# Order of VectorE's work and of the halves in a gated attention and mixture-of-experts kernel, and a plane of its own for the last expert

### What does this kernel compute?

```python
x = x + tanh(g_xattn[0]) * xattn(ctx, layernorm(x), mask, g1, b1, g2, b2, Wq, Wkv, Wout)
x = x + tanh(g_ffn[0]) * moe(layernorm(x), gate_w, wi_gate, wi_up, wo)

# xattn: q from the latents; k, v from [context ; latents]
weight = softmax(where(mask, (q * s) @ (k * s).T, -max))       # 64 x 128 per head
out = (weight @ v) @ Wout
# moe
p, idx = top_k(softmax(x @ gate_w.T), 2);  p = p / sum(p)
for k in range(2):                       # each choice has capacity 320 per expert
    pos = cumsum(onehot(idx[:, k])) - 1; valid = pos < 320
    h = silu(disp @ wi_gate.T) * (disp @ wi_up.T)
    out += where(valid, p[:, k] * (h @ wo.T)[idx[:, k], pos], 0)
```

### What was edited?

- VectorE's order in a slot: the mix's remainder, the next unit's row maximum, then the remainder of the transposed probabilities; the copy of `XT` and the latents' remainder move from the front of slot 7 to behind all three.
- Units of a group run over the four sequences for heads 0 to 7 first, then for heads 8 to 15. `out_heads` waits for less, and the last group's first four heads run in its slot 7.
- Some TensorE work of the routing changes its place in the slots.
- The last expert writes its rows to a plane `y_late` of its own, which both choices share and which is zeroed on the chip. It needs a weight plane `wts_late`, and 16 more weighted sums at the end. The loads of `y_tokens` wait for seven experts instead of eight, and the last expert's sends wait no longer for those of the expert before.

```diff
@@ -362,6 +367,9 @@
                 store_x1(n - 2, p)
+                if n == 2:
+                    sp.dma_start(y_late.rearrange("(c p) d -> p c d", p=P),
+                                 empty[:, 0:D].unsqueeze(1).broadcast_to((P, NT, D))).then_inc(late_empty, 16)
@@ -401,19 +409,20 @@
                 load_inputs(e, e % 2)
-            sp.wait_ge(y_sent, 16 * SC * E)
+            sp.wait_ge(y_sent, 16 * SC * (E - 1))
 ...
                         "(c p) d -> p c d", p=P)).then_inc(picked[r], 16)
+            sp.wait_ge(late_sent, 16 * SC)
             for r in range(4):
-                if r < 3:
-                    sp.wait_ge(final_done, r + 1)
-                else:
-                    sp.wait_ge(last_quarter_done, 1)
+                sp.dma_start(late[:, 4 * r:4 * r + 4], y_late[r * 512:(r + 1) * 512, :].rearrange(
+                    "(c p) d -> p c d", p=P)).then_inc(late_in[r], 16)
+            for r in range(4):
+                sp.wait_ge(final_done, 4 * r + 4)
                 sp.dma_start(out_flat[r * 512:(r + 1) * 512, :].rearrange("(c p) d -> p c d", p=P),
-                             final[:, 4 * r:4 * r + 4]).then_inc(stored, 16)
+                             part[:, 4 * r:4 * r + 4]).then_inc(stored, 16)
@@ -528,6 +537,9 @@
                 apart(pool)
+                pool.tensor_tensor(wts_late[:, bass.ds(n * TC, TC), :], wts_g[:],
+                                   onehot[:, :, E - 1].rearrange("p (c k) -> p c k", k=TOP_K), ALU.mult
+                                   ).then_inc(late_kept, 1)
@@ -585,9 +597,14 @@
             def send_rows(e, p, c):
-                pool.indirect_dma_start(y_tokens, bass.IndirectOffsetOnAxis(row_i[:, p, c:c + 1], 0),
-                                        ye[:, p, c], None, bounds_check=TOP_K * N - 1, oob_is_err=False
-                                        ).then_inc(y_sent, 16)
+                if isinstance(e, int) and e == E - 1:
+                    pool.indirect_dma_start(y_late, bass.IndirectOffsetOnAxis(row_i[:, p, c:c + 1], 0),
+                                            ye[:, p, c], None, bounds_check=N - 1, oob_is_err=False
+                                            ).then_inc(late_sent, 16)
+                else:
+                    pool.indirect_dma_start(y_tokens, bass.IndirectOffsetOnAxis(row_i[:, p, c:c + 1], 0),
+                                            ye[:, p, c], None, bounds_check=TOP_K * N - 1, oob_is_err=False
+                                            ).then_inc(y_sent, 16)
@@ -610,16 +627,9 @@
             experts(expert)
-            pool.wait_ge(y_sent, (E - 1) * 16 * SC)
+            pool.wait_ge(late_empty, 16)
 ...
             send_piece(E - 1, 1, 1)
-            for r in range(3):
-                quarter = slice(4 * r, 4 * r + 4)
-                pool.wait_ge(first_part_done, 4 * r + 4)
-                pool.wait_ge(second_part_done, 4 * r + 4)
-                pool.tensor_tensor(final[:, quarter], part[:, quarter], scaled[:, quarter], ALU.add
-                                   ).then_inc(final_done, 1)
@@ -707,6 +717,8 @@
                     u = g * HALVES + i
+                    if tail and i == 3:
+                        copy_xnt(g - 2)
@@ -720,8 +732,6 @@
                         X_round(g + 1, 1 - p)
-                    if tail and i == 2:
-                        copy_xnt(g - 2)
@@ -870,12 +880,12 @@
             def scores(g, p, u, i, early):
-                b, hf = divmod(i, 2)
+                hf, b = divmod(i, GB)
 ...
                     pe.wait_ge(xt_copied, g + 1)
-                if i < 2:
-                    pe.wait_ge(q_copied, g * 8 + 4 * i + 4)
+                if i % GB == 0:
+                    pe.wait_ge(q_copied, g * 8 + i + 4)
@@ -902,13 +912,13 @@
                     pe.wait_ge(px_lo, v)
-                product(px_bank[:], lambda a: X[:, p, a, i // 2], lambda b: probs_t[:, i % 2, b], 512
+                product(px_bank[:], lambda a: X[:, p, a, i % GB], lambda b: probs_t[:, i % 2, b], 512
 ...
                 if h0 == 0:
-                    pe.wait_ge(px_lo, n * HALVES + HALVES - 1)
+                    pe.wait_ge(px_lo, n * HALVES + GB)
@@ -957,6 +967,8 @@
                         pe.wait_ge(wt_copied, 6)
+                    if tail and i == 3:
+                        transpose_xn(g - 2, p)
@@ -970,25 +982,27 @@
                         combine_weights(4 + i)
-                    if tail and i == 3:
-                        route_logits(g - 2)
 ...
                         out_heads(g - 1, 1 - p, *heads[i])
-                    if tail and i == 0:
-                        transpose_y(g - 2)
 ...
                         transpose_probs(u - 1, i - 1, start and i == 1)
-                    if tail and i == 2:
-                        transpose_xn(g - 2, p)
+                    if tail and i == 0:
+                        if more:
+                            pe.wait_ge(xt_copied, g + 2)
+                        transpose_y(g - 2)
+                    if tail and i == 3:
+                        route_logits(g - 2)
 ...
                         transpose_y(g - 1)
+                    if not more and i == 7:
+                        out_heads(g, p, 0, HEADS // 4)
@@ -1020,9 +1034,8 @@
             turn_weights(0)
-            out_heads(NG - 1, 1, 0, 4)
+            out_heads(NG - 1, 1, HEADS // 4, HEADS // 2)
             mix(LAST - 1, NG - 1, 1, HALVES - 1, False)
-            out_heads(NG - 1, 1, 4, HEADS // 2)
@@ -1270,15 +1285,15 @@
                     row_recip(u, i)
-                    if ln and i == 7:
-                        copy_xt(g + 2, p, r_bank)
-                        lat_rest(g + 2, p, r_bank)
 ...
                         px_rest(u - 2, p if i >= 2 else 1 - p, (i - 2) % HALVES)
+                    if not (not more and i == 7):
+                        row_max(u + 1, i + 1, start and i < 1)
 ...
                         probs_rest(u - 1, i - 1)
-                    if not (not more and i == 7):
-                        row_max(u + 1, i + 1, start and i < 1)
+                    if ln and i == 7:
+                        lat_rest(g + 2, p, r_bank)
+                        copy_xt(g + 2, p, r_bank)
@@ -1372,16 +1390,26 @@
             dve.wait_ge(wts_kept, NG + 1)
+            dve.wait_ge(late_kept, NG + 1)
+            dve.tensor_tensor(wt_late[:], wts_late[:, :, 0], wts_late[:, :, 1], ALU.add).then_inc(late_weighed, 1)
 ...
             dve.wait_ge(first_part_done, NT)
-            dve.wait_ge(second_part_done, NT)
-            quarter = slice(NT - 4, NT)
-            dve.tensor_tensor(final[:, quarter], part[:, quarter], scaled[:, quarter], ALU.add
-                              ).then_inc(last_quarter_done, 1)
+            for r in range(4):
+                quarter = slice(4 * r, 4 * r + 4)
+                dve.wait_ge(second_part_done, 4 * r + 4)
+                dve.tensor_tensor(part[:, quarter], part[:, quarter], y_pick[:, 1, quarter], ALU.add
+                                  ).then_inc(both_done, 1)
+            dve.wait_ge(both_done, 4)
+            dve.wait_ge(late_weighed, 1)
+            for r in range(4):
+                dve.wait_ge(late_in[r], 16)
+                for c in range(4 * r, 4 * r + 4):
+                    dve.scalar_tensor_tensor(part[:, c], late[:, c], wt_late[:, c:c + 1], part[:, c],
+                                             ALU.mult, ALU.add).then_inc(final_done, 1)
```

More of the change, by code:

```diff
@@ L77, in flamingo_block @@
         y_tokens = nc.dram_tensor("y_tokens", (TOP_K * N, D), F32).ap()
+        y_late = nc.dram_tensor("y_late", (N, D), F32).ap()
         x1_tokens = nc.dram_tensor("x1_tokens", (N, D), F32).ap()
@@ L138, in flamingo_block @@
         wts_all = sb("wts_all", [P, NT, TOP_K])
+        wts_late = sb("wts_late", [P, NT, TOP_K])
+        wt_late = sb("wt_late", [P, NT])
         row_i = sb("row_i", [P, 2, SC], U32)
@@ L194, in flamingo_block @@
             part = sb("part", [P, NT, D], F32, fourth)
-            scaled = sb("scaled", [P, NT, D], F32, fourth)
-            final = sb("final", [P, NT, D], F32, fourth)
+            late = sb("late", [P, NT, D], F32, fourth)
         sc_bank = [bank("sc0"), bank("sc1")]
@@ L244, in flamingo_block @@
         picked = [sem(f"picked{r}") for r in range(4)]
+        late_empty, late_sent, late_kept = sem("late_empty"), sem("late_sent"), sem("late_kept")
+        late_in = [sem(f"late_in{r}") for r in range(4)]
+        late_weighed = sem("late_weighed")
         first_part_done, second_part_done = sem("first_part_done"), sem("second_part_done")
-        final_done, last_quarter_done, stored = sem("final_done"), sem("last_quarter_done"), sem("stored")
+        both_done, final_done, stored = sem("both_done"), sem("final_done"), sem("stored")
         def apart(eng):
@@ L426, in const @@
                 count[0] += 1
-            for s in (wts_kept, counts_step, y_copied):
+            for s in (wts_kept, late_kept, counts_step, y_copied):
                 pool.sem_inc(s, 1)
@@ L795, in _ @@
```

(8 more changed lines are left out.)

### What does the profiler show before the change?

The page is one execution under the profiler, slowest core; times in us unless marked ns, Lnnn a source line. Parts: engine busy times, 40 slices in busy tenths (PEclk is TensorE's granted clock), DMA queues, the critical chain, the costliest instruction groups (busy, mean ns, idle before and its releaser), DMA issues.

```text
span 451.2 us, 8755 instructions
## 1 busy us (share of the span) xinstructions
PE 383.9 (85%) x2769; PEld 352.9 (78%) x2769; DVE 283.0 (63%) x786; ACT 292.7 (65%) x962; POOL 226.8 (50%) x289
## 2 busy tenths in 40 slices
PE   3699889989999999999999898787799999999600
PEld 3598778978988988989989886686599999998500
DVE  2516766668868778778776667658765555555415
ACT  3268778778788778877787766536665655566313
POOL 5413624525565664754852633625136766666632
PEclk9999999999999999999999999796999999999955
DMA  6992000000130131030030030080511111120054
GB/s 188 225 238 65 24 1 1 25 2 12 37 93 24 33 99 32 15 93 12 12 107 1 25 95 1 24 240 29 163 31 35 36 47 51 57 58 21 24 148 142
DMA packets 44116, 28.95 MB, mean 64 GB/s; under 512 B 2957, under 2 KB 41115, under 8 KB 44080
## 3 DMA queue, kind: packets, MB, share of 16 engines
q1 hardware_dynamic: 41472, 24.30, 20.8%
q0 software_dynamic: 2304, 4.20, 2.8%
q10 hardware_dynamic: 304, 0.01, 0.0%
HBM read 17.46 MB, written 11.57 MB: 64 GB/s over the span
## 4 chain that ended last, share of the span: by engine, by line
DVE 26%; ACT 25%; issue 16%; PE 13%; POOL 9%; DMA 7%; SPq 1%; DVEq 0%; POOLq 0%; ACTq 0%
ACT probs L679 17%; DVE neg_max L1175 9%; DVE px L1129 7%; ACT px L692 6%; DVE probs_t L1129 5%; POOL y_tokens L588 5%; DMA y_tokens<-ye,row_i 4%; PE pxb L805 3%; POOL hid L583 2%; PE q L805 2%; PE yb L805 2%; DMA y_pick<-y_tokens 1%; DMA wkv_sb<-in_L_xattn_Wkv_dram 1%; DVE XT L1141 1%; DVE ye L1342 1%
## 5 line engine op out<-in xcount | busy, mean ns | idle before, releaser
L679 ACT ACTIVATE probs<-sc,neg_max 128x128 f32<-128x128 f32 x256 | 90.5, 366 | 59.2 <-DVE neg_max L1175 59.2
L506 POOL TENSOR_TENSOR probs<-probs,rsums 128x512 f32<-128x512 f32 x64 | 66.6, 1041 | 66.5 <-DVE rsums L1180 66.2
L886 PE MATMUL sc<-XT,q 128*128 128x128 f32 x512 | 67.6, 275 | 0.0
L805 PE MATMUL pxb<-probs_t,X 128*128 128x512 f32 x192 | 58.3, 412 | 7.3 <-DVE probs_t L1129 7.1
L886 PEld LDWEIGHTS sc<-XT,q 128*128 128x128 f32 x512 | 62.2, 192 | 0.7
L805 PE MATMUL q<-lat_t,A 128*128 128x256 f32 x360 | 58.2, 299 | 3.6 <-DVE lat_t L1129 3.0
L805 PE MATMUL yb<-px,Bw 128*128 128x256 f32 x384 | 57.4, 292 | 2.2 <-DVE px L1129 2.2
L1129 DVE TENSOR_TENSOR px<-pxb,px 128x512 fp32r<-128x512 f32 x64 | 44.2, 690 | 20.4 <-ACT px L692 20.3
L775 ACT ACTIVATE silu<-sc 128x320 f32<-128x320 f32 x64 | 28.0, 437 | 41.0 <-PE q L805 40.6
L805 PEld LDWEIGHTS yb<-px,Bw 128*128 128x128 f32 x384 | 50.5, 195 | 3.7 <-DVE px L1129 3.6
L679 ACT ACTIVATION_READ_ACCUMULATOR probs<-sc,neg_max 128x1 f32 x256 | 52.0, 203 | 0.0
(11 more groups left out here) (182 smaller groups left out, 759.8 us busy)
## 6 DMA issues: line engine op xcount, KB each, us to landing
x_slots<-empty SPq DMA_DIRECT2D x1, 2580.0 KB, 21.3
xe<-x_slots SPq DMA_DIRECT2D x8, 322.5 KB, 3.1
y_tokens<-empty SPq DMA_DIRECT2D x1, 2048.0 KB, 25.7
y_pick<-y_tokens SPq DMA_DIRECT2D x8, 256.0 KB, 4.9
ew_early<-in_L_ffn_wi_gate_dram SPq DMA_DIRECT2D x5, 256.0 KB, 2.9
ew_early<-in_L_ffn_wi_up_dram SPq DMA_DIRECT2D x5, 256.0 KB, 3.3
ew_early<-in_L_ffn_wo_dram SPq DMA_DIRECT2D x5, 256.0 KB, 4.6
tok<-in_ctx_dram SPq DMA_DIRECT2D x8, 128.0 KB
```

What stands on the lines that cost most here:

```text
L506: pool.tensor_tensor(probs[:, i % 2], probs[:, i % 2], rsums[:, i % 2].unsqueeze(2).broadcast_to((P, PAIRS, P)), ALU.mult).then_inc(norm_d ...
L679: act.activation(probs[:, r, j], sc_bank[r][:, j * P:(j + 1) * P], ACT.Exp, bias=neg_max[:, r, j:j + 1], accum_out=sums[:, r, j:j + 1]).th ...
L805: mm = pe.matmul(o, w(a), v(b), start=start and t == 0, stop=stop and t == 2, **kw)
L886: mm = pe.matmul(s[:, j], flat(q[:, p, b, h:h + 2]), XT[:, p, b], start=False, stop=j == PAIRS - 1, skip_group_check=True)
```

### How long did it take before?

| what | value |
|---|---|
| time, median of 3 | 452.51 us |
| profiled execution, own time / its span | 453.14 / 451.2 us |
| mean granted clock of TensorE, share of full | 0.962 |
| PE busy | 383.9 us (85%) |
| ACT busy | 292.7 us (65%) |
| DVE busy | 283.0 us (63%) |
| POOL busy | 226.8 us (50%) |
| attention groups, about | 31 to 288 us |
| expert weights, last routing | 288 to 322 us |
| experts | 322 to 427 us |
| loads of `y_pick` issued from | 433.05 us |
| last of them used from | 443.37 us |

### What did the forecast say?

Prediction: TensorE, 31.27 of 32.30 us busy, takes over as limit in steady groups; 2.5 + 4 + 2 + 1 + 1.4 + 2 = about 13 us saved, giving 440 us, range 433 to 447.

### Faster or slower?

New time over old: 0.9907, so faster.

The changed kernel takes 448.93 us (median of 6 runs, 447.82 to 450.42) against 452.67 us of the kernel before in the same rounds: a ratio of 0.9907, 95% interval 0.9885 to 0.9929. The forecast was 440 us. The profiled execution took 450.21 us, its span is 448.4 us.

What follows compares the result with a forecast made beforehand.

Steps and rivals of the forecast that it cites:

- a slot's cycle of 3.3 us: Steady attention groups: maximum first shortens exponentials, round, mix remainder, maximum by about 0.6 us; two-head slots fall to about 3.6 us.
- the wait ahead of the first output head: Steady attention groups: the head-0 wait was claimed to go, as part of 0.5 us saved per group.
- The slots with three heads: Steady attention groups: slots with three heads of the output product cannot fall from 3.93 us, as TensorE is full.
- the price of the late remainder: Start of a group: TensorE's wait for the latents' remainder before the first projection costs some 1.5 us.
- The five steady groups together: Attention: four slots at 0.35 us, head-0 wait gone, less 1.5 us; 0.5 us saved per group, 2.5 us together.
- The last group: 4 us from seven slots at 0.6 us: Last attention group: TensorE has idle time, so the full 0.6 us falls out of about seven slots, 4 us.
- the first group, forecast 2 us shorter: First attention group, without output heads: claimed to give 2 us.
- The one before the last, forecast 1 us shorter: Attention group before the last: claimed to give 1 us.
- Four heads of the last output product moved: 1.4 us: Last group's output product: four heads move into idle TensorE time, 1.4 us gained.
- The end: 2 us: After the experts: picks can start near 425.8 us, not 433.05; VectorE's added sums take most back, 2 us left.
- The counter case named in the forecast: Late remainder stalls TensorE over 2 us in six groups, loads collide with picks: about 455 us; slower given 0.08.

### Why the prediction had the direction right and the time wrong

The forecast was 440 us; 448.93 us were measured against 452.67 us. The main cause of so small a gain is one move of the change: VectorE's remainder of the next latents now stands behind the mix's remainder, the maximum and the probabilities' remainder, and TensorE waits for it at the start of a group. With this remainder and the copy of `XT` beside it put back to the front the kernel took 439.58 us, 9.35 us less; the kernel before with only these two moved back took 461.24 us, 8.65 us more. The forecast had the move in its sum at too low a price, and had a gain for the slots of attention that did not come. Two steps of it failed in attention, and what it had outside was too small.

- **The step that failed first: a slot's cycle of 3.3 us.** The forecast said that with the maximum taken first, the cycle exponentials, round, mix remainder, maximum would be 0.6 us shorter, so that slots with two output heads fall from 3.93 to some 3.6 us and TensorE limits them. But the probabilities' remainder, now behind the maximum, also feeds TensorE. The cycle that came in its place runs scores, maximum, probabilities' remainder, mix, transposes, scores, and takes 3.78 us. With the remainder of the latents early, so without its cost, the five steady groups (1 to 5) took 4.6 us less than before, where the forecast's gains for them come to 10 us (1.4 us from four slots and, as its total of 0.5 us needs, 0.6 us from the wait ahead of the first output head, in each). That wait was 0.23 us long in group 4 of the kernel before, and with the remainder early no slot there is below 3.78 us. The third slot fell from 4.81 to 3.78 us, where TensorE had waited 0.57 us for the routing's normalised tokens; that work now stands in the next slot, and the forecast had no term for it. The slots with three heads kept their length (4.15 and 3.93 us), as forecast.
- **The second: the price of the late remainder.** The forecast said that the first projection of a group would come some 1.5 us later, and this was right: it came 2.96 us after the group's first product instead of 1.40 us. It put the cost to the same 1.5 us, with nothing for the clock. After TensorE's 1.79 us of waiting its granted clock fell from 1.00 to 0.50 for 3.41 us in groups 2 to 5, and the products behind the wait took 1.4 to 1.8 times as long. Group 4 went from 32.35 to 34.34 us. With 12 products of no use put into the wait, the clock stayed at 1.00 and the group took 32.75 us; with the remainder early 31.72 us. So such a group loses 2.6 us, 1.6 us of it to the clock and 1.0 us to the wait. The Trainium skill, page "TensorE: Matmul & The Clock Gate", Part 1, says that a gate sets this clock between two levels (1.2 and 2.4 GHz) by how busy the engine has been of late; the records agree, with 0.50 and 1.00 and nothing between. Groups 1 and 6 lose 0.8 and 1.0 us in their first slot against the kernel with the remainder early, with 1.00 throughout. The executions without a trace fit: the mean granted clock was 0.950 to 0.961 in the changed kernel and 0.965 to 0.971 with the remainder early, 0.951 to 0.966 in the kernel before and 0.936 to 0.945 in it with only the remainder late.
- **The five steady groups together.** Forecast: 2.5 us less. Measured: 6.7 us more. Of the 9.2 us between them, 5.4 us are gains that did not come (10 us forecast, 4.6 us with the remainder early) and 3.8 us the late remainder's price (7.5 us forecast, 11.3 us by the difference between the two kernels).
- **The last group: 4 us from seven slots at 0.6 us.** Measured: 0.6 us from its first to its eighth scores, and 1.0 us where only the maximum was moved. The same cycle of 3.78 us holds it. For the same reason the first group, forecast 2 us shorter, became 0.4 us longer (its fifth slot went from 3.15 to 3.79 us). The one before the last, forecast 1 us shorter, became 0.5 us longer; there the late remainder is the cause, as with it early the group is 0.4 us shorter than before.
- **Four heads of the last output product moved: 1.4 us.** Measured between last scores and first expert product: 4.1 us. The larger part is the granted clock, 0.91 in place of 0.83 over that stage, which the forecast did not have. Heads first alone gave 3.8 us there, the maximum first alone 2.5 us at the same 0.91, so some 1.3 us are left for the heads.
- **The end: 2 us.** Measured: 5.4 us in the trace, and with the plane alone 4.25 us by the medians. The last sum ended at 445.79 us where 446.40 us was the end before, with experts that started 2.6 us later; so this part gained 3.2 us, not 2 us, as the loads started 0.9 us earlier than the forecast's 425.8 us, counted from the same start of the experts. The other 2.2 us lie behind the last sum, and the forecast had nothing for them. They are GpSimd's: in the kernel before its last addition ran from 443.69 to 445.00 us, its closing drain ended at 450.98 us, and the kernel ended 0.2 us later, though the wait for the last store was over at 448.78 us. The change gives these additions to VectorE; GpSimd's drain ends at 440.92 us, and the kernel ends 0.4 us after the wait for the last store.

Outside the five steady groups the terms nearly cancelled, and that was luck: the first group and the last two gained 7.3 us less than forecast, the stages behind attention 6.1 us more, mostly by a granted clock and a drain that the forecast did not have. The counter case named in the forecast, a stall of TensorE at the start of six groups, was the mechanism of the loss; its price was put to the wait's length, and the clock was not in it.

### What carries over to other kernels?

When operations change places in an engine's queue, list what comes later by it, and look for its waiter on the fullest engine: here an operation of 0.4 us, three places later, cost 9 us. A wait of TensorE in a stage where it is otherwise full has to be priced twice, once for its length and once for the clock behind it; the granted clock in a row of the stage shows the second part at once, and feeding the engine in the wait separates the two. The Trainium skill, page "Perfetto Trace Analysis", Matmul Optimizations, advises matmuls back to back for the same reason; the group at 1.00 clock with 12 products thrown in, 1.6 us shorter than without them, agrees. A cycle read from one engine's waits is not the next cycle: go once through all that stands behind the moved operation, here the probabilities' remainder, which held a slot at 3.78 us where 3.3 us were forecast. And where the profile puts a closing wait to an engine that was long done, read the drains of all engines.

### What did the runs show of the hardware?

- A wait of 1.79 us in a group of 34 us, with TensorE busy all the time behind it, was followed by a granted clock of 0.50 for 3.41 us. A wait of 1.71 us two groups on was not. The length alone does not tell them apart: in the kernel before with only the latents' remainder late, a wait of 2.75 us in group 1 was not followed by a fall, one of 2.76 us in group 2 and one of 1.88 us in group 6 were. What does is open.
- Where the half-clock stretches fall in the stage behind attention changed from kernel to kernel (mean 0.83, 0.87, 0.91, 0.95), with 37.1 to 41.2 us for nearly the same work. In the kernel with TensorE fed 2.2 us went back there. Each kernel has one trace, and the mean clock of a whole execution of the kernel before ranged from 0.951 to 0.966, so how much of this belongs to the kernel and how much to the execution is not shown.
- What follows the last sum is set by GpSimd's closing drain in the kernels with the old end. Duration three times, then start, before and in the changed kernel:

```profile
L60 POOLq DRAIN  x1: 7322/7322/7322, 443.7 to 443.7; - x1
```

```profile
L60 POOLq DRAIN  x1: 9782/9782/9782, 431.1 to 431.1; - x1
```

  Before, the drain ends at 450.98 us, 5.98 us after GpSimd's last addition and 2.04 us after SyncE was done with the stores; the semaphores of the end follow at once. Changed, it ends at 440.92 us, 6.66 us after GpSimd's last send, and nothing waits for it. SyncE's waits show the same 2 us, but put them to TensorE's queue, whose own drain was over at 426.33 us (before) and 428.94 us (changed):

```profile
SPq L60 <- PEq L60: 2.2, 1, 2.2
```

```profile
SPq L60 <- PEq L60: 0.2, 1, 0.2
```

  All four kernels with the plane end 2.6 us after the last sum, all four without it, whose GpSimd still adds, 4.8 us. The additions were not moved alone.
